# A graph network on one core: the dense products of the first step spread evenly over the gathered tiles

## The edit

The lead at the start stays three dense products. From there on the remaining 22 x 60 dense tiles are dealt out to the 25 turns in proportion to the gathered tiles of each (PACE), so that the lead falls to none at the end of the step. The close of a sum in the first step waits for its dense product as well. The loads of degrees (DEG_TURN) and of the rows for the second step follow the new order. Class B gets its own buffers for gathered rows and one-hots, and its own semaphores, instead of the first three sets of the ring.

```diff
-    RING = 8
+    RING = 7
+    BSET = RING
+    ALL_SETS = RING + SETS["B"]
...
+        G_B01 = ring[:, AW + 2 * RING * SET * P:AW + 2 * RING * SET * P + 2 * SET * P].bitcast(F16)
...
+        OH_B = late[:, 0:TB * P].bitcast(F16)
+        G_B2 = late[:, TB * P:2 * TB * P - 2 * SET * P].bitcast(F16)
...
-        def uses(cls, s, k, i):
-
-            if i < SETS["B"]:
-                return number(cls, s, k)
+        def set_of(cls, i):
+
+            return BSET + i if cls == "B" else i
+
+        def uses(cls, s, k):
+
+            if cls == "B":
+                return s
             return number(cls, s, k) - b_before(cls, s, k)
...
+        TILES_TO = [sum(TILES[cls] for cls, _ in FIRST_STEP[:q]) for q in range(NCH + 1)]
+
+        def first_pace(tiles):
+
+            return LEAD * T1 + (NCH - LEAD) * T1 * tiles // TILES_TO[NCH]
+
+        PACE = [first_pace(n) for n in TILES_TO]
+        DEG_TURN = [first_pace(TILES_TO[q] + (TILES_TO[q + 1] - TILES_TO[q]) * 5 // 6) // UT - 1 for q in range(NCH)]
...
                             load_a(u, chunk_of(*(FIRST_STEP[d + 1] if d + 1 < NCH else first_chunk(1))))
-                            if u == 4 and d >= LEAD:
-                                first_degrees(d - LEAD)
-                    first_degrees(NCH - 3)
-                    for u in range(4):
-                        reload_rows(0, u)
-                    first_degrees(NCH - 2)
-                    reload_rows(0, 4)
-                    first_degrees(NCH - 1)
-                    reload_rows(0, 5)
+                            if d * UNITS + u in DEG_TURN:
+                                first_degrees(DEG_TURN.index(d * UNITS + u))
+                            if d == NCH - 1:
+                                reload_rows(0, u)
...
                     if cls == "C":
                         if s == 0:
-                            act.wait_ge(set_done[SETS["C"] - 1], uses("C", 0, k, SETS["C"] - 1) + 2)
-                        else:
-                            act.wait_ge(dense_done, q * UNITS + UNITS)
+                            act.wait_ge(set_done[set_of("C", SETS["C"] - 1)], uses("C", 0, k) + 2)
+                        act.wait_ge(dense_done, q * UNITS + UNITS)
...
                 def first_body(cls, s, k, buf, prev):
                     q = number(cls, s, k)
                     n = TILES[cls]
+                    turns = PACE[q + 1] - PACE[q]
                     last = [min(g // SET * SET + SET, n) - 1 for g in range(n)]
-                    when = [(2 * g + 1) * T1 // (2 * n) for g in last]
+                    when = [(2 * g + 1) * turns // (2 * n) for g in last]
...
-                    for t in range(T1):
+                    for t in range(turns):
...
-                        if q + LEAD < NCH:
-                            first_dense(q + LEAD, t)
+                        first_dense((PACE[q] + t) // T1, (PACE[q] + t) % T1)
```

More of the change, by code:

```diff
@@ L141, in build_fast @@
         hr = sb("hr", [P, T1, 2 * H], F16)
-        ring = sb("ring", [P, (T1 * CHUNK + 2 * RING * SET * CHUNK) // 4], I32)
+        ring = sb("ring", [P, (T1 * CHUNK + 2 * RING * SET * CHUNK) // 4 + 2 * SET * P], I32)
         AW = T1 * CHUNK // 4
@@ L160, in build_fast @@
         stage16 = [stage_w[:, a * BATCH * CHUNK // 4:(a + 1) * BATCH * CHUNK // 4].bitcast(U16) for a in range(3)]
-        assert LW + 3 * BATCH * CHUNK // 4 <= NT * P and NT * P + 2 * GK * P <= AW + 2 * RING * SET * P
+        assert LW + 3 * BATCH * CHUNK // 4 <= NT * P and NT * P + 2 * GK * P <= AW + 2 * RING * SET * P + 2 * SET * P
         work = sb("work", [P, 8704], I32)
@@ L231, in build_fast @@
         fill = late[:, GK * P:GK * P + T2C]
+        OH_B = late[:, 0:TB * P].bitcast(F16)
+        G_B2 = late[:, TB * P:2 * TB * P - 2 * SET * P].bitcast(F16)
+        assert 2 * TB * P - 2 * SET * P <= GK * P + GK * P // 2
         slots = sb("slots", [P, 2 * K2], I32)
@@ L347, in build_fast @@
         tables_ready = sem("tables_ready")
-        gathered = [step_sem(f"gathered_{a}_{j}") for a in range(2) for j in range(SET)]
+        gathered = [step_sem(f"gathered_{a}_{j}") for a in range(2) for j in range(SET)] + [step_sem(f"gathered_b_{j}") for j in range(2)]
         oh_ready = [step_sem(f"oh_ready_{i}", b) for i, b in enumerate(
-            ("idx_loaded_0", "idx_loaded_1", "idx_loaded_2", "idx_loaded_3", "slots_filled_1", "rec_loaded", "tables_ready", "x_loaded_0"))]
+            ("idx_loaded_0", "idx_loaded_1", "idx_loaded_2", "idx_loaded_3", "slots_filled_1", "rec_loaded", "tables_ready", "x_loaded_0"))
+                    ] + [step_sem(f"oh_ready_b_{i}") for i in range(2)]
         set_done = [step_sem(f"set_done_{i}", b) for i, b in enumerate(
-            ("edges_padded", "edges_loaded", "fill_ready", "zeros_ready", "zeros_stored", "rec_filled", "weights_loaded", "iota_done"))]
+            ("edges_padded", "edges_loaded", "fill_ready", "zeros_ready", "zeros_stored", "rec_filled", "weights_loaded", "iota_done"))
+                    ] + [step_sem(f"set_done_b_{i}") for i in range(2)]
         sp_turns = step_sem("sp_turns", "lnT_copied")
@@ L428, in b_before, with tile_rows, tile_hots @@
             return s + (1 if cls == "C" and not is_ahead(cls, s, k) else 0)
-        def uses(cls, s, k, i):
-            if i < SETS["B"]:
-                return number(cls, s, k)
+        def set_of(cls, i):
[3 more added lines that the diff above has]
+                return s
             return number(cls, s, k) - b_before(cls, s, k)
         def rows_before(cls, s, k, i):
[L438 to L442, removed]
+            return uses(cls, s, k) * size(cls, i)
+        def tile_rows(cls, g):
+            if cls != "B":
+                return G[:, g * 2 * H:(g + 1) * 2 * H]
+            if g < 2 * SET:
+                return G_B01[:, g * 2 * H:(g + 1) * 2 * H]
+            return G_B2[:, (g - 2 * SET) * 2 * H:(g - 2 * SET + 1) * 2 * H]
+        def tile_hots(cls, g, w):
+            return (OH_B if cls == "B" else OH)[:, g * HALF:g * HALF + w]
         def size(cls, i):
@@ L504, in build_fast @@
         assert all(number(cls, 0, k) == q for q, (cls, k) in enumerate(FIRST_STEP)) and len(FIRST_STEP) % len(sumT) == 1
+        TILES_TO = [sum(TILES[cls] for cls, _ in FIRST_STEP[:q]) for q in range(NCH + 1)]
[3 more added lines that the diff above has]
+        DEG_TURN = [first_pace(TILES_TO[q] + (TILES_TO[q + 1] - TILES_TO[q]) * 5 // 6) // UT - 1 for q in range(NCH)]
+        assert all(PACE[q] > q * T1 and PACE[q + 1] <= (q + LEAD + 1) * T1 for q in range(NCH)) and PACE[NCH] == NCH * T1
+        assert all(PACE[q] < (DEG_TURN[q] + 1) * UT <= PACE[q + 1] for q in range(NCH))
         def run_step(eng, s, body):
@@ L694, in _ @@
                                 if g % SET == 0:
-                                    pool.wait_ge(set_done[i], uses(cls, s, k, i) + 1)
+                                    pool.wait_ge(set_done[set_of(cls, i)], uses(cls, s, k) + 1)
                                 nc.gpsimd.indirect_dma_start(
-                                    G[:, g * 2 * H:(g + 1) * 2 * H], None, hrows,
-                                    bass.IndirectOffsetOnAxis(ap=idx_tab[:, col + g:col + g + 1], axis=0)).then_inc(gathered[i], 16)
+                                    tile_rows(cls, g), None, hrows,
+                                    bass.IndirectOffsetOnAxis(ap=idx_tab[:, col + g:col + g + 1], axis=0)).then_inc(gathered[set_of(cls, i)], 16)
             pool.wait_ge(tables_ready, 1)
@@ L984, in _ @@
                 pe.sem_inc(gates_done, 1)
-                for i in range(RING):
+                for i in range(ALL_SETS):
                     pe.sem_inc(set_done[i], 1)
@@ L996, in gather_tile @@
                     if g % SET == 0:
-                        pe.wait_ge(gathered[i], rows_before(cls, s, k, i) * 16 + 16 * size(cls, i))
-                        pe.wait_ge(oh_ready[i], uses(cls, s, k, i) + 1)
+                        pe.wait_ge(gathered[set_of(cls, i)], rows_before(cls, s, k, i) * 16 + 16 * size(cls, i))
+                        pe.wait_ge(oh_ready[set_of(cls, i)], uses(cls, s, k) + 1)
                     w = windows(cls, g)
                     for a in range(2):
-                        mm = pe.matmul(sumT[buf][:, w[0] * WIN:(w[-1] + 1) * WIN], lhsT=G[:, (2 * g + a) * H:(2 * g + a + 1) * H],
-                                       rhs=OH[:, g * HALF:g * HALF + len(w) * WIN], start=False, stop=False, skip_group_check=True)
+                        mm = pe.matmul(sumT[buf][:, w[0] * WIN:(w[-1] + 1) * WIN], lhsT=tile_rows(cls, g)[:, a * H:(a + 1) * H],
+                                       rhs=tile_hots(cls, g, len(w) * WIN), start=False, stop=False, skip_group_check=True)
                     if g % SET == size(cls, i) - 1:
-                        mm.then_inc(set_done[i], 1)
+                        mm.then_inc(set_done[set_of(cls, i)], 1)
                 W = [slice(g * P, (g + 1) * P) for g in range(3)]
@@ L1482, in close_with_self @@
```

(15 more changed lines are left out.)

## What the kernel has to compute

```python
# x (12500, 128) f32; 212500 edges (src, dst) sorted by dst; weights 128 wide
def step(h, _):
    messages = h[col] @ W_msg.T + b_msg
    agg = segment_sum(messages, row, num_segments=12500)
    gi = agg @ W_ih.T + b_ih
    gh = h @ W_hh.T + b_hh
    r = sigmoid(i_r + h_r); z = sigmoid(i_z + h_z)
    n = tanh(i_n + r * h_n)
    return (1.0 - z) * n + z * h, None
h = maximum(layernorm(x), 0)
h, _ = scan(step, h, None, length=5)
out = x + h
```

## Baseline

| what | value |
|---|---|
| time, median of 3 | 5297.38 us |
| the profiled execution's span | 5295.2 us |
| PE busy | 4969.6 us (94%) |
| DVE busy | 2590.3 us (49%) |
| POOL busy | 3751.4 us (71%) |
| PE busy in the stretch 1300 to 1350 us / POOL | 50.00 us / 36.33 us |
| the same in 1775 to 1800 us (25 us) / POOL | 9.72 us / 19.42 us |
| PE idle before 976.48 us, waiting for the first gathers | 42.10 us |
| longest wait of POOL for PE in the first step, ending 1718.34 us | 26.34 us |

### One profiled run, no edit

How to read it: one execution, slowest core, us unless ns; L and a number is a source line. 1 busy time by engine, 2 the same in 40 slices (tenths; PEclk the granted TensorE clock), 3 DMA queues, 4 the chain that set the end, 5 groups by cost and what they waited for, 6 DMA issues and landing times. The chain is left out here.

```text
span 5295.2 us, 80372 instructions
## 1 busy us (share of the span) xinstructions
PE 4969.6 (94%) x26501; PEld 2539.4 (48%) x26502; DVE 2590.3 (49%) x6993; ACT 861.8 (16%) x1421; POOL 3751.4 (71%) x3869
## 2 busy tenths in 40 slices
PE   5588888699999699999999999999999999999998
PEld 1344444355555345555555555555555555555554
DVE  8899993356666633433333433333343333333332
ACT  7666662000000000000000000000000000000000
POOL 3777777777776777677777677777767777757774
PEclk7799999899999799999999999999999999999999
DMA  5255555466666466666676666666666667566654
GB/s 170 68 165 164 164 165 167 118 183 183 175 174 173 114 195 182 185 181 181 176 203 179 183 180 181 180 188 192 178 184 181 181 179 212 177 182 188 189 177 125
DMA packets 1036729, 916.12 MB, mean 173 GB/s; under 512 B 507905, under 2 KB 771453, under 8 KB 1036412
## 3 DMA queue, kind: packets, MB, share of 16 engines
q1 hardware_dynamic: 482262, 661.95, 40.1%
q0 software_dynamic: 123920, 212.72, 15.0%
q10 hardware_dynamic: 430358, 39.09, 6.0%
HBM read 766.27 MB, written 147.15 MB: 172 GB/s over the span
## 5 line engine op out<-in xcount | busy, mean ns | idle before, releaser
L696 POOL DMA_INDIRECT f_ring<-fast_hrows,f_work x3175 | 3070.9, 967 | 1208.7 <-issue 950.6
L990 PE MATMUL f_ps_a<-f_ring,f_hr 128*128 128x512 fp8e4 (+1 forms) x13560 | 3017.1, 375 | 6.9 <-DMA f_ring<-fast_adj 6.9
L990 PEld LDWEIGHTS f_ps_a<-f_ring,f_hr 128*128 128x128 f16 x13560 | 1308.2, 98 | 1473.8 <-issue 138.2
L1500 DVE TENSOR_SCALAR f_ring<-f_iota_h,f_work 128x128 f16<-128x128 f16 (+1 forms) x3175 | 614.0, 283 | 1026.8 <-PE f_ps_a L1002 984.8
L674 POOL DMA_INDIRECT fast_rec<-f_slots x656 | 645.1, 983 | 213.7 <-issue 199.6
L1002 PE MATMUL f_ps_a<-f_ring 128*128 128x128 f16 (+1 forms) x5726 | 542.7, 237 | 62.9 <-DMA f_ring<-fast_hrows,f_work 62.7
L1424 DVE SCALAR_TENSOR_TENSOR f_work<-f_deg,f_bias_c,f_ps_c 128x512 f32<-128x512 f32 x125 | 93.5, 748 | 1009.8 <-PE f_ps_deg L1029 1009.8
L1002 PEld LDWEIGHTS f_ps_a<-f_ring 128*128 128x128 f16 x5726 | 440.8, 98 | 260.8 <-DMA f_ring<-fast_hrows,f_work 68.1
L792 ACT ACTIVATE f_work<-f_work,f_bsum 128x512 f32<-128x512 f32 x125 | 90.2, 722 | 2223.4 <-DVE f_work L1424 2223.4
L1374 DVE TENSOR_SCALAR f_ring<-f_iota_h,f_work 128x256 f16<-128x256 f16 x1536 | 413.2, 373 | 0.0
L949 PE MATMUL f_ps_deg<-f_ring,f_sel 128*128 128x512 fp8e4 x1536 | 395.6, 381 | 0.0
(11 more groups left out here) (322 smaller groups left out, 3164.3 us busy)
## 6 DMA issues: line engine op xcount, KB each, us to landing
f_ring<-fast_adj SPq DMA_DIRECT2D x750, 640.0 KB, 4.2
fast_adj<-f_ring SPq DMA_DIRECT2D x192, 512.0 KB, 3.2
f_ring<-fast_hrows,f_work POOLq DMA_INDIRECT x3175
f_deg<-fast_deg SPq DMA_DIRECT2D x125, 256.0 KB
fast_hrows<-f_work ACTq DMA_DIRECT2D x400, 64.0 KB
f_hr<-fast_hrows SPq DMA_DIRECT2D x24, 640.0 KB, 7.1
fast_rec<-f_slots POOLq DMA_INDIRECT x656, 2.4
fast_hrows<-f_deg SPq DMA_DIRECT2D x1, 6528.0 KB, 39.4
```

Of the source, the lines that this page charges most:

```text
L696: nc.gpsimd.indirect_dma_start(G[:, g * 2 * H:(g + 1) * 2 * H], None, hrows, bass.IndirectOffsetOnAxis(ap=idx_tab[:, col + g:col + g + 1], ...
L990: mm = pe.matmul(sumT[buf][:, 0:cols], lhsT=hr[:, t, a * H:(a + 1) * H], rhs=a_f8[:, t * CHUNK:t * CHUNK + cols], start=(t == 0 and a == 0 ...
L1500: ins = nc.vector.tensor_scalar(OH[:, g * HALF:g * HALF + w], iota_h[:, 0:w], loc[:, bass.ds(col + g, 1)], HOT, ALU.is_equal, ALU.mult)
```

## Expected

TensorE bounds the first step's early turns, gathers its last three; spreading lets GpSimd run unheld. A gain of 59 us less 10 us of stall makes 49 us, hence 5247 us, range 5234 to 5264 us.

## Timing with the edit

The kernel now needs 0.76% less time.

The change made the kernel faster: 5256.57 us (median of four, 5255.77 to 5257.73) against 5296.56 us for the kernel before in the same comparison, a ratio of 0.9924 with a 95% interval of 0.9912 to 0.9936. That is 40 us less. The prediction had 5247 us in a range of 5234 to 5264 us.

A forecast was written before the change was run, and what follows sets the result against it.

The forecast's parts named there:

- The turn: A turn of the first step costs TensorE 35.08 - 6 x 0.445 = 32.4 us, as much as GpSimd.
- one pace: In the first step's turns, TensorE at 32.4 us costs as much as GpSimd, which is then never held.
- The gain "at best": GpSimd, never held in the first step, finishes its 635 tiles at 1770 us instead of 1829 us, gaining 59 us.
- The stall at B: In the first step, TensorE stalls 8 to 13 us for VectorE's close of B, whose turn shrinks to some 16 us.
- Not made good: The first step's stall of 8 to 13 us at B stays lost, since both engines have the same pace.
- B's own buffers bring nothing: In the later steps, bound by TensorE as before, B's own buffers bring nothing.
- The way to a slower kernel: Second step's start: last closes and row reload stop TensorE over 59 us, to about 5310 us; chance of slower 0.02.

## Afterwards

### Why the prediction was right, and where its sum was off

The change deals the dense products of the first step out over all 25 turns, where before the last three turns had none. The main cause of the gain is this spreading, shown by the run with it alone: 41.5 us earlier at the second turn of the second step, a ratio of 0.9928 to the kernel before, against 40.1 us and 0.9924 for the whole change. Before, TensorE bound the first 22 turns, at 35.1 us for a full one, and was then starved, busy 21.65 of 50 us at 1750 to 1800 us with a granted clock of 0.60. After, a full turn costs it 32.4 us, and it is busy all the time at the end.

**The turn was sized rightly.** The prediction took 35.08 us less six dense tiles, 32.4 us, and measured were 32.43 us. It said that GpSimd would then no longer be held: its waits for TensorE fell from 55.3 us to none. It also said that both engines would keep one pace. They nearly do: up to B the turns take 33.0 us on average, 26 tiles of GpSimd's 1.270 us, and TensorE waits 20.1 us for gathers in all; behind B they take TensorE's 32.4 us.

**The gain "at best" was the term that was sized too high.** The prediction took the median duration of a gather, 0.944 us, and a gap of 0.31 us, and got 1.26 us a tile and an end of the gathers at 1770 us, 59 us before 1829 us. (26 tiles of its 1.257 us are 32.7 us, not the 32.6 us that it gives; nothing hangs on that.) Two things are off in it. The pace of GpSimd when nothing holds it was (1763.8 - 969.8) / 625 = 1.270 us, since some issues take longer than the median, and the last of the 635 issues ended at 1776.6 us, 6.6 us later than 1770 us. And the 1829 us are the time at which TensorE added the last tile, while its issue had ended at 1826.4 us: an issue was set against an addition, which is 2.6 us. The gathers came 49.8 us earlier, not 59 us. These 9.2 us are the 9 us by which 5256.6 us lies above 5247 us. In the rest two more errors cancel, by luck: the second step started 15.1 us after the end of the gathers where it was 3.0 us before, so 12.1 us were lost and not 10 us, and the first turn of the second step gave back 2.1 us, of which the prediction had none.

Where the longer issues fall, these rows show in one place. GpSimd, kernel after, timeline:

```profile
1382.51 0.94 POOL L722 DMA_INDIRECT f_ring<-fast_hrows,f_work  x1 [0.30 <-issue]
1383.75 1.20 POOL L722 DMA_INDIRECT f_ring<-fast_hrows,f_work  x1 [0.30 <-issue]
1385.26 1.17 POOL L722 DMA_INDIRECT f_ring<-fast_hrows,f_work  x1 [0.31 <-issue]
1386.73 1.15 POOL L722 DMA_INDIRECT f_ring<-fast_hrows,f_work  x1 [0.30 <-issue]
```

and VectorE, same kernel and view:

```profile
1383.44 0.69 DVE L1460 TENSOR_TENSOR f_work<-f_work 128x512 f32<-128x512 f32 x1
1384.92 0.69 DVE L1462 TENSOR_TENSOR f_work<-f_hT,f_work 128x512 f32<-128x512 f32 x1 [0.79 <-ACT f_work L822]
1385.65 0.69 DVE L1464 TENSOR_TENSOR f_work<-f_work 128x512 f32<-128x512 f32 x1
1386.38 0.69 DVE L1470 TENSOR_TENSOR f_hT<-f_work 128x512 f32<-128x512 f32 x1
```

The three gathers that take 1.15 to 1.20 us are those that overlap VectorE's operations on two f32 tiles in SBUF; their neighbour takes 0.94 us. It is the same all over the first step of this trace. Of the 635 issues 47 took over 1.1 us, and 46 of these overlap a TENSOR_TENSOR of VectorE with both inputs in SBUF. Of the 99 issues that overlap only an operation on two tiles of which one lies in PSUM, none took over 1.0 us. But 73 of the 119 issues that overlap the first kind took no longer than 1.1 us. The Trainium skill, page "SBUF — State Buffer", section "SBUF: two separate sides", says that VectorE with two inputs in SBUF and a GpSimd operation that reads SBUF lock each other out of a shared pair of ports, for the whole instruction. The trace agrees as to which operations coincide with the longer issues, but not as to the whole instruction: VectorE's 0.69 us go with some 0.2 us more in an issue, and with less in most issues. No run took the overlap away, so it isn't shown to be the cause.

**The stall at B was there, of the size predicted.** The prediction held that B's turn, cut to 23 dense tiles and some 16 us, would be too short for VectorE's work in it, and priced the stall at 8 to 13 us. B's turn took 1683.37 - 1666.52 = 16.9 us, and TensorE then waited 8.77 us for B's close. VectorE's rows of the kernel after show why:

```profile
1676.25 0.75 DVE L1449 SCALAR_TENSOR_TENSOR f_work<-f_deg,f_bias_c,f_ps_c 128x512 f32<-128x512 f32 x1 [5.67 <-PE f_ps_deg L1054]
...
1688.80 4.81 DVE L1524 TENSOR_SCALAR f_ring<-f_iota_h,f_work 128x128 f16<-128x128 f16 x24
1693.29 0.68 DVE L1510 SCALAR_TENSOR_TENSOR f_work<-f_ps_a,f_hT 128x512 f32<-128x512 f32 x1
```

It can begin only when TensorE has made the gates' products of the chunk before, at 1676.2 us, and is then at work almost without a pause until the close ends at 1694.0 us, 17.7 us; TensorE has 9.0 us of work left in that time. The 24 one-hots in it took 4.8 us, where the prediction had 6.8 us. The clock fell in TensorE's wait: the ten matmuls behind it took 4.45 us where ten take 2.32 us in the next turns, and the granted clock from 1690 to 1700 us was 0.54. All in all the turn behind B took 1727.24 - 1683.37 = 43.9 us in place of 32.4 us, 11.4 us more. The Trainium skill, page "TensorE: Matmul & The Clock Gate", Part 1, gives 426.7 ns from one 512-column matmul to the next at the half clock and 215.7 ns at the full one; here it was (1698.26 - 1694.02) / 10 = 424 ns against (1763.55 - 1761.39) / 10 = 216 ns.

The close is where this stall shows, and VectorE's whole work in the turn is its cause, as the prediction listed it. With the close moved ahead, the wait for it was 0.77 us and the time was no shorter, 5257.9 us at a ratio of 0.9924: the wait moved to the degrees, 3.03 us behind the same one-hots, and the clock fell there. With 53 dense tiles in B's turn the wait was 0.49 us, yet TensorE was through at 1694.6 us as before at 1694.0 us; 3.7 us came back at the start of the second step, from four dense tiles fewer behind B and from the clock that stayed full. The step from "TensorE waits at the close" to "the close is what costs" would have failed, had it been used for a repair.

The kernel before had a stall of the same kind, which the prediction didn't mention. The dense product of chunk B has half the columns (256), so the turn that carried it was short, 22.4 us, and TensorE waited behind it for VectorE (kernel before, timeline):

```profile
1633.63 4.14 PE L990 MATMUL f_ps_b<-f_ring,f_hr 128*128 128x512 fp8e4 x10 [6.03 <-DVE f_work L1486]
```

The turn with this wait took 43.1 us in place of 35.1 us. It has no counterpart at that place after the change. What its 8 us were worth in the time, no run shows.

**"Not made good" held.** The prediction said that the stall isn't made good since both engines have the same pace. Behind B, TensorE does its turns in 32.4 us without a wait, to the end of the step, so it had nothing to make the time good with; GpSimd had issued its last gather of the step 15 us before TensorE added it. With dense products half as wide, 12 us less work in each turn, TensorE waited for gathers again behind B, and so did make its wait at the close good (11.9 us there). That step ended within 1 us of the same time all the same, with GpSimd as the bound at a slower pace of 1.283 us. From the changed kernel's own rows, less work for TensorE could bring some 12 us here at most before GpSimd bounds the step: the two engines are near balance.

**B's own buffers bring nothing beside the spreading, as far as the times can tell.** The prediction said so for the later steps only. Put in alone, with the old order, they gave 13 us (ratio 0.9975, interval 0.9966 to 0.9985): GpSimd's longest wait fell from 26.3 to 16.6 us, and the starved turns had more tiles at hand. With the spreading GpSimd doesn't wait for room at all, with or without them. The two parts treat the same loss.

**The way to a slower kernel didn't show.** The prediction named the closes that wait for the last dense tile and the rows reloaded behind it. The turn that opens the second step has no wait of TensorE at all after the change. It took 35.1 us (1791.68 to 1826.75 us), where before it took 37.2 us (1829.34 to 1866.50 us), since it began at a low clock and waited 1.2 us for a gather. These are the 2.1 us of gain that the prediction didn't have.

### What to carry to other kernels

When one engine works ahead and another feeds it at a steady pace, look at the end of the stage: a lead that is used up early can leave turns in which that work is gone and the feeder is all that counts. Spread the work by the feeder's pace, so that both end together, and size the feeder by its mean (busy time and gaps over a stretch in which nothing holds it), not by its median. Compare like with like: the issue of the last piece with an issue, its arrival with an arrival. A turn cut short for one engine must still have room for the whole work of the others in it; if it hasn't, moving the one instruction at which the wait shows mostly moves the wait.

### What the runs showed of the hardware beyond what was expected

GpSimd's issue of an indirect gather of 128 rows isn't constant: 0.94 us in the median, and often 1.15 to 1.20 us beside VectorE's f32 operations on two tiles in SBUF (46 of the 119 issues that overlap one took over 1.1 us, against 1 of the other 516), and up to 1.43 us in single cases, so that the mean pace was 1.270 us with the gap. In the run with half as wide dense products it was 1.283 us: 57 of 119 such issues were long there, and why is open.

TensorE's clock was found at the lower of its two levels, 1.2 in place of 2.4 GHz, after waits of a few microseconds. In the kernel after, the granted clock was 0.54 from 1690 to 1700 us, behind the wait of 8.77 us. With the close moved ahead it was 0.50 from 1697 to 1703 us, behind waits of 0.8, 1.4 and 3.0 us with short stretches of work between them.
